# An audio tower's fused kernel: the residual kept in the PSUM bank of the tokens, and the bias rows taken off TensorE

### What does this kernel compute?

```python
# x: (32, 750, 8); PATCH 16, STRIDE 8 -> 92 tokens per sequence, D = 128, E = 256
h = patches @ W + b                                  # token projection
z = _layernorm(h)
norm = jnp.linalg.norm(z, axis=-1, keepdims=True) * H ** (-0.5)
xn = z / jnp.maximum(norm, EPS) * ln_g
act = jax.nn.silu(xn @ uv_w.T + uv_b)                # u, v (256 each), base (128)
base = _rope(base[:, :, None, :] * gamma + beta)     # q, k
qk = jnp.einsum('bsd,btd->bst', q, k) + w_bias[idx]
kernel = jnp.square(jax.nn.relu(qk / SQRT_S))
out = (u * jnp.einsum('bst,bte->bse', kernel, v)) @ o_w.T + o_b + z
h = h + out
h = h + ffn_fp8(_layernorm(h), weight)               # scales from the largest magnitudes of all of it
```

### What does the change do?

The residual is written into the tokens' own bank in place of `h2` (save the last group). The output product accumulates onto it, with no bias row of its own, and `join` becomes that bank plus the output bias, which is loaded as a tile of 128 equal rows. When a join has read a bank, VectorE copies the token bias into it, and the tokens of groups 4 to 7 accumulate onto that. The banks are dealt anew: four for tokens, two as the ring, and two (`kv_ps`) that serve the kernel-times-value products, and between them the scores and both kinds of transposes. The token transposes move between the two value halves, the high and low parts come earlier in the steps of ScalarE and VectorE, the scores' bias is added ahead of the second statistics, and the weight's largest magnitude is found in step 2 in place of the start.

```diff
-            return (ring[1], kv_ps[0], so_ps)[i][:, 0:UV_PART[i][1] - UV_PART[i][0]]
+            return (ring[1], kv_ps[0], tok_ps[3])[i][:, 0:UV_PART[i][1] - UV_PART[i][0]]
...
         def tokens_bank(g):
 
-            return kv_ps[1] if g.n == 2 else h_ps[g.par] if g.n < 2 else h_ps[(g.n + 1) % 2]
+            return tok_ps[g.n % 4]
 
         def scores_bank(g):
 
-
-            return h_ps[g.n % 2] if g.late() else so_ps
-
-        def swapped_bank(g):
-
-            return kv_ps[0] if g.first() else scores_bank(g)
+            return tok_ps[0] if g.last() else kv_ps[0]
 
         def out_bank(j):
 
-            return (so_ps, h_ps[0], h_ps[1])[j]
+            return (ring[0], tok_ps[0], tok_ps[3])[j]
 
         def yT_bank(g):
 
-            return so_ps if g.last() else tr_ps
+            return ring[0] if g.last() else kv_ps[1] if g.n < G - 3 else tok_ps[1]
...
             load_x(Group(0, 2))
-            sp.dma_start(wffn[:, :], ffn_w).then_inc(ffnw_in, 16)
             load_x(Group(0, 3))
             sp.dma_start(biasT[:, :], bias_t).then_inc(bias_in, 16)
             sp.dma_start(wo[:, :, :], o_t.rearrange("(c p) d -> p c d", p=128)).then_inc(wo_in, 16)
+            sp.dma_start(obias[:, :], o_rows).then_inc(obias_in, 16)
+            sp.dma_start(tbias[:, :], t_rows).then_inc(tbias_in, 16)
+            sp.dma_start(wffn[:, :], ffn_w).then_inc(ffnw_in, 16)
...
-                    if g.late():
-                        pe.wait_ge(res_ready, min(g.n + 2, G))
+                    if g.last():
+                        pe.wait_ge(swp_silu, 2)
                     else:
-                        wait(pe, h2_ready, g.n)
+                        wait(pe, prod_ready, 2 * g.n - 1)
+                    if g.n == WEIGHT_STEP + 1:
+                        pe.wait_ge(wmax_read, 1)
                     wait(pe, rope_ready, 2 * (g.n + 1))
                     for b in range(GB):
                         last = mm(per_batch(scores_bank(g)[0:S, :], b), per_batch(kT[g.par], b), per_batch(qT[g.par], b),
...
-                    if (g + 3).there():
-                        wait(pe, low_ready, g.n + 4)
+                    if g.last():
+                        pe.wait_ge(h2_ready, G)
+                    elif g.n < G - 3:
+                        wait(pe, low_ready, min(g.n + 4, G))
                     else:
-                        wait(pe, low_ready, G)
-                        if g.last():
-                            pe.wait_ge(h2_ready, G)
-                        else:
-                            wait(pe, yT_ready, g.n)
+                        pe.wait_ge(h2_ready, G - 2)
+                        wait(pe, yT_ready, g.n)
                     for j, t0 in enumerate(TILE):
                         last = nc.tensor.transpose(yT_bank(g)[:, t0:t0 + 128], yn[g.par][:, j, :], ident)
                     last.then_inc(yt_ready, 1)
...
-                pe.wait_ge(h2_ready, g.n)
+                pe.wait_ge(silu_done, 5 * G)
...
-                        pe.wait_ge(wuvl_ready, 3)
+                        pe.wait_ge(wuvl_ready, 1)
...
-                    if g.n in (3, 4):
-                        before = {3: 0, 4: 1}[g.n]
-                        pe.wait_ge(xn_ready, before + 1)
-                        pe.wait_ge(res_ready, before + 1)
-                    else:
-                        wait(pe, res_ready, g.n - 1 if g.n > 4 else 0)
+                    if g.n == 3:
+                        pe.wait_ge(wuvl_ready, 3)
...
+            def tokens_onto_bias(g):
+                if g.there():
+                    ps = tokens_bank(g)
+                    pe.wait_ge(bias_laid, g.n - 3)
+                    wait(pe, x_in[g.n % 4], 16 * (g.n // 4 + 1))
+                    for j, t0 in enumerate(TILE):
+                        last = mm(ps[:, j * D:(j + 1) * D], xT[g.n % 4][:, t0:t0 + 128], wtok[:, :],
+                                  start=False, stop=(j == NT - 1), skip_group_check=True)
+                    last.then_inc(h_ready, 1)
+
+            def transpose_tokens(g):
+                if g.there():
+                    wait(pe, xn_ready, g.n + 1)
+                    wait(pe, yT_ready, g.n - 3)
+                    for j, t0 in enumerate(TILE):
+                        last = nc.tensor.transpose(kv_ps[1][:, t0:t0 + 128], xn[g.par][:, j, :], ident)
+                    last.then_inc(xt_ready, 1)
...
-                        pe.wait_ge(res_ready, g.n)
-                    split_product(swapped_bank(g)[:, 0:T], (wswp[:, 0, :], wswp[:, 1, :]),
+                        pe.wait_ge(h2_ready, G - 3)
+                    split_product(scores_bank(g)[:, 0:T], (wswp[:, 0, :], wswp[:, 1, :]),
                                   (xnTh[g.par][:, :], xnTl[g.par][:, :]), True, True).then_inc(swp_ready, 1)
...
-                if k.n != -1:
+                if k.n > 0:
+                    tokens_onto_bias(k + 3)
+                elif k.n != -1:
                     tokens(k + 3)
...
+                    else:
+                        pe.wait_ge(wuvl_ready, 2)
                     for half in range(2):
+                        if half == 1:
+                            transpose_tokens(k + 2)
                         ps = ring_use(g, 1 + half)
                         if g.first():
                             mm(ps[0:S, :].rearrange("p (b e) -> p b e", b=2), ones2[:, 0:S],
...
                                                  b2 == 0 and not g.first(), b2 == 1)
                         last.then_inc(ring_ready, 1)
...
-                if g.there():
-
...
-                    for j, t0 in enumerate(TILE):
-                        last = nc.tensor.transpose(tr_ps[:, t0:t0 + 128], xn[g.par][:, j, :], ident)
-                    last.then_inc(xt_ready, 1)
-                    if g.c == 0:
-                        centre(1)
-                        centre(2)
-                        keep_clock(ring[0], FILL[2])
-                if isinstance(k.n, int) and k.n == -1:
-                    pe.wait_ge(wmax_part, 1)
-                    pe.wait_ge(swp_silu, 1)
-                    spread(kv_ps[0], wmag).then_inc(wmax_all, 1)
+                if g.first():
+                    tokens(g + 2)
+                    pe.wait_ge(uv_in, 16)
+                    pe.wait_ge(rows_ready, 1)
+                    pe.wait_ge(uvrow_ready, 1)
+                    pe.wait_ge(unit_ready, 1)
+                    pe.wait_ge(centring_ready, 1)
+                    centre(0)
+                    pe.wait_ge(con_in, 16)
+                    transpose_tokens(g)
+                    centre(1)
+                    centre(2)
+                    keep_clock(ring[0], FILL[2])
                 g = k
                 if g.there():
 
...
                     wait(pe, prod_ready, 2 * g.n)
                     wait(pe, kern_ready, g.n + 1)
                     for c in range(2):
-                        if g.first() and c == 1:
-                            pe.wait_ge(xn_ready, 3)
-                            pe.wait_ge(res_ready, 3)
+                        if c == 1:
+                            wait(pe, low_ready, min(g.n + 3, G))
+                            wait(pe, yT_ready, min(g.n - 1, G - 3))
                         for b in range(GB):
                             last = mm(per_batch(kv_ps[c], b), vv[g.par][:, b, c * 128:(c + 1) * 128],
...
+                    if not g.first():
+                        pe.wait_ge(wuvl_ready, 3)
                     for c in range(2):
                         project_features(g, 3 + c, c * 128)
+                if k.n == WEIGHT_STEP:
+                    pe.wait_ge(wmax_part, 1)
+                    pe.wait_ge(prod_ready, 2 * k.n + 1)
+                    spread(kv_ps[0], wmag).then_inc(wmax_all, 1)
                 g = k
                 if g.there():
 
                     if g.c == 0:
                         pe.wait_ge(wo_in, 16)
-                    wait(pe, kern_ready, g.n + 1)
-                    if g.late():
-                        pe.wait_ge(h2_ready, g.n)
                 if g.last():
                     output_by_tile(g)
                 elif g.there():
-                    to = so_ps[:, 0:NT * D].rearrange("p (j d) -> p j d", j=NT)
-                    mm(to, ones2[:, :], row2[:, R_OB:R_OB + D].unsqueeze(1).to_broadcast([128, NT, D]),
-                       start=True, stop=False)
+
+                    pe.wait_ge(res_ready, g.n + 1)
+                    ps = tokens_bank(g)
                     for c in range(2):
                         wait(pe, prod_ready, 2 * g.n + c + 1)
                         for j, t0 in enumerate(TILE):
-                            last = mm(so_ps[:, j * D:(j + 1) * D], prod[g.par][:, c, t0:t0 + 128], wo[:, c, :],
-                                      start=False, stop=(j == NT - 1 and c == 1))
+                            last = mm(ps[:, j * D:(j + 1) * D], prod[g.par][:, c, t0:t0 + 128], wo[:, c, :],
+                                      start=False, stop=(j == NT - 1 and c == 1), skip_group_check=True)
```

(85 more changed lines are left out.)

### Where does the old version spend its time?

How to read it: one execution, slowest core, us unless ns; L and a number is a source line. 1 busy time by engine, 2 the same in 40 slices (tenths; PEclk the granted TensorE clock), 3 DMA queues, 4 the chain that set the end, 5 groups by cost and what they waited for, 6 DMA issues and landing times. The chain is left out here.

```text
span 99.9 us, 2060 instructions
## 1 busy us (share of the span) xinstructions
PE 89.1 (89%) x663; PEld 80.2 (80%) x663; DVE 82.6 (83%) x282; ACT 63.6 (64%) x148; POOL 52.5 (53%) x62
## 2 busy tenths in 40 slices
PE   5982999799899999999999999899899999949950
PEld 2571898689799999999999999799799985628830
DVE  5699989699986986999698699489999987799930
ACT  3725878584384788499399758966836115897630
POOL 1587593308069838938975993891729154000000
PEclk9999999999999999999999999999999999999999
DMA  2970000041041005004201100300000000002694
GB/s 56 331 231 2 0 0 3 0 99 58 0 97 54 3 12 144 2 0 87 70 3 37 42 0 0 75 7 0 0 0 0 0 7 3 0 0 57 180 261 105
DMA packets 6332, 5.06 MB, mean 51 GB/s; under 512 B 817, under 2 KB 6193, under 8 KB 6322
## 3 DMA queue, kind: packets, MB, share of 16 engines
q1 hardware_dynamic: 5904, 4.74, 17.6%
q10 hardware_dynamic: 418, 0.20, 0.8%
HBM read 2.30 MB, written 1.51 MB: 38 GB/s over the span
## 5 line engine op out<-in xcount | busy, mean ns | idle before, releaser
L537 PE MATMUL bank<-kern,vv 92*128 92x92 f32 x128 | 15.6, 275 | 0.9 <-ACT kern L656 0.9
L537 PEld LDWEIGHTS bank<-kern,vv 92*128 92x128 f32 x128 | 14.9, 192 | 1.5 <-issue 1.5
L809 POOL TENSOR_TENSOR pcos<-base,con 128x368 f32<-128x368 f32 x8 | 7.8, 972 | 14.3 <-ACT base L635 14.3
L837 POOL TENSOR_SCALAR yn<-h,mv,rr 128x128 f32<-128x128 f32 x18 | 14.1, 798 | 1.0 <-POOL rr L827 1.0
L962 DVE SCALAR_TENSOR_TENSOR prod<-bank,uT 128x368 f32<-128x368 f32 x16 | 8.5, 534 | 5.2 <-PE bank L537 5.2
L635 ACT ACTIVATE uT<-bank 128x368 f32<-128x368 f32 x14 | 6.4, 475 | 9.2 <-PE bank L341 9.1
L827 POOL TENSOR_TENSOR rr<-powin,expo 128x3 f32<-128x3 f32 x8 | 7.2, 899 | 7.9 <-DVE powin L1009 7.9
L854 POOL TENSOR_TENSOR rr<-powin,expo 128x6 f32<-128x6 f32 x7 | 9.4, 1337 | 2.2 <-DVE powin L1099 2.2
L566 PE MATMUL bank<-wo,prod 128*128 128x128 f32 x84 | 10.5, 274 | 0.0
L566 PEld LDWEIGHTS bank<-wo,prod 128*128 128x128 f32 x84 | 10.4, 191 | 0.0
L635 ACT ACTIVATE vv<-bank 92x512 f32<-92x512 f32 x16 | 9.1, 588 | 0.9 <-PE bank L341 0.7
(11 more groups left out here) (156 smaller groups left out, 243.2 us busy)
## 6 DMA issues: line engine op xcount, KB each, us to landing
xT<-patches SPq DMA_DIRECT2D x8, 184.0 KB, 2.9
bswp<-base SPq DMA_DIRECT2D x12, 92.0 KB, 2.2
out<-h SPq DMA_DIRECT2D x7, 128.0 KB, 1.9
wuv<-uv_t SPq DMA_DIRECT2D x1, 320.0 KB, 3.2
out<-h SPq DMA_DIRECT2D x1, 224.0 KB, 2.6
out<-h SPq DMA_DIRECT2D x2, 112.0 KB, 2.6
con<-consts SPq DMA_DIRECT2D x1, 156.0 KB, 3.6
wo<-o_t SPq DMA_DIRECT2D x1, 128.0 KB, 3.1
```

The costliest lines, as they stand in the source:

```text
L537: last = mm(per_batch(kv_ps[c], b), vv[g.par][:, b, c * 128:(c + 1) * 128], per_batch(kern[g.par], b), start=True, stop=True)
L837: last = nc.gpsimd.tensor_scalar(yn[g.par][:, j, :], h2[:, (g.n * NT + j) * D:(g.n * NT + j + 1) * D], mv2[g.par][:, j, 0:1], rr2[g.par][: ...
```

### How long did it take before?

| | |
|---|---|
| time, median of 3 runs | 101.25 us (101.24 to 101.42) |
| the profiled execution | 101.74 us, its span 99.9 us |
| PE busy | 89.1 us (89%), 663 matmuls |
| VectorE (DVE) busy | 82.6 us (83%) |
| ScalarE (ACT) busy | 63.6 us (64%) |
| GpSimd (POOL) busy | 52.5 us (53%) |
| granted TensorE clock | full, in all 40 slices |

### What was expected?

The prediction took TensorE to bound the kernel in steps 1 to 6, at 8.53 us a step. Its terms summed as 101.25 - 2.2 + 0.3 = 99.4 us, range 98.3 to 101.2.

### Did it help?

The kernel now needs 9.7% more time.

The changed kernel takes 111.28 us (median of 4 runs, 110.87 to 112.64); the kernel before took 101.33 us beside it. The ratio is 1.097 (95% interval 1.094 to 1.100). The profiled execution has a span of 109.4 us, 99.9 before. The 112.64 us is a slow run, and the ratio leaves it out.

What follows compares the result with a forecast made beforehand.

Steps and rivals of the forecast that it cites:

- The starts count: 2.2 us removed from TensorE.: On TensorE: seven output-bias matmuls at 0.17 us and four token-bias matmuls at 0.26 us removed, saving 2.2 us.
- VectorE goes from 7.3 to 7.8 us, under 8.1.: VectorE in a step: the token-bias copy, about 0.47 us, raises busy starts from 7.3 to 7.8, under TensorE's 8.1 us.
- The strongest way to slower: the second kv product waits for the low bits, 0.5 us in seven steps, 102.6 us.: Shared kv bank: second kv product waits for low bits, 0.5 us in seven steps, ending at 102.6 us; slower 0.14.
- Given back at the start: 0.6 us, less 0.3 for the weight maximum.: At the start: group 3's tokens wait for third low weights behind two rotations, costing 0.6 us; removed weight maximum returns 0.3.

### Why was the prediction wrong?

I had forecast 99.4 us, range 98.3 to 101.2, with 0.80 for faster. The kernel became slower by 10 us, to 111.3. The main cause is order, not work: the change put VectorE's new and moved operations into two loops that then took 9.9 and 9.5 us a step where TensorE had needed 8.53, and put a bank that TensorE needs at the start behind two rotations. Three moves in VectorE's queue, with all work left as it is, brought 111.3 to 102.5 us: the gains (two small operations that make offset and factor of the normalised tokens) ahead of the join, the low bits (what the high part of the transposed tokens leaves over) ahead of a rotation, and at the start the third low weights before the second half rotation.

**"The starts count: 2.2 us removed from TensorE."** The work did go: 652 matmuls, not 663, and the output product starts right behind what stood ahead of the bias row. But a matmul's hold is only saved where TensorE is what the step ends on. Before, it was busy for 8.53 of 8.53 us of a step; after, for 36.3 of the 40.1 us of four steps. Even with the three orders mended the step is 8.8 us. The gain is nowhere seen.

**"VectorE goes from 7.3 to 7.8 us, under 8.1."** This is the step that failed, and it failed in two ways. The copy cost about what I said (0.58 us more from the join to what follows, 0.47 forecast). But a sum of busy time says nothing of what stands ahead of what. There was a loop from the join over second statistics, GpSimd's power, normalised output and sines, and VectorE's rotations and maximum back to the join. Before, it took 8.53 us, only 0.36 of them idle, so that it needed about 8.2 us by itself (an estimate from these times), although VectorE stood idle for 0.90 us elsewhere in the step. The copy, put ahead of the statistics, lengthened it. Second, the copy moved the gains onto GpSimd's cosine product: a 0.16 us operation on three or six values took 0.88 to 0.94 us in three steps. In one step 0.66 us for the copy, 0.76 for the held gains and 0.22 on GpSimd and behind it, less 0.29 as the wait for TensorE's scores went, make the 8.53 into 9.88. I read VectorE's idle time ahead of the kv product and the scores, 0.90 and 0.32 us, as room for anything; the first was room only for what hangs on that product, and the second was all that the loop had. With only the gains put ahead of the join, the copy kept, the kernel took 106.9 us, 4.4 us less.

**"The strongest way to slower: the second kv product waits for the low bits, 0.5 us in seven steps, 102.6 us."** By its own terms the sum is 102.9 (99.4 and 7 x 0.5). The mechanism was right, and its size was wrong: TensorE waited 3.6 us there, in five steps, but by this wait the whole head of VectorE's step (join, copy, gains, scores' bias, statistics, rotation, low bits) became part of TensorE's loop, and a step grew by more than the wait. The low bits put ahead of the rotation, and nothing else, gave 106.9 us, though the other loop shortened a little in that run as well. With the other loop cut, by making the sines ahead of the normalised output and the maximum one step later, the time did not fall at all (112.3 us; the moved maximum put 0.46 us into the loop over the low bits), and the low bits earlier on top of that gave 107.4. I should have given this the main place, since each step's chain could be added up from the rows: high part, low bits, kv product.

**"Given back at the start: 0.6 us, less 0.3 for the weight maximum."** Mis-sized: 3.96 us were lost by the base product of group 2. The scores of group 0 started at 21.09, not 18.85 us (2.24 us). TensorE stood idle for 2.13 us ahead of the tokens of group 3, its granted clock was then 0.50 from 20.2 to 22.9 us, the lower of its two levels, 1.2 GHz, and the first kv wait of 1.15 us stood in the same step. With the third low weights made before the second half rotation the clock stayed at 1.00, group 2 came 2.96 us earlier, and the kernel took 107.9 us.

**What I left out: the clock.** After 1.00 us of idle time near 55 us the clock fell a second time, to 0.52 from 57.4 to 60.8 us, and that step took 11.38 us; in the run with only the low weights moved the same step, at full clock, took 9.78, 1.6 us less. The step behind it took 8.98 us against 9.82, so over both it is 0.8 us. The page TensorE: Matmul & The Clock Gate of the Trainium skill (Part 1) has the same two levels, and puts them down to how busy TensorE has been recently; the trace agrees in the levels, and both falls came behind idle times, of 2.13 and 1.00 us. Not each idle time brought one: none came behind the 1.15 us ahead of 26.64. The falls are not the main cause: the run with the low weights moved, at full clock over its whole span, was still 6 us above the kernel before.

**What stays open.** The single moves don't add up to shares: gains, low bits, low weights and the copy's removal each gave 3.4 to 4.4 us alone, while the first three of them together gave 8.7. Each of them alone also took the low clock near 57 us away, and such a sum counts that 0.8 us (an estimate from the two steps above) again each time; the rest of the overlap is not taken apart, as they act on the same two loops. That the shared bank itself, with all orders as before, would cost nothing was not tried, as the eight banks leave none for the transposes alone. The mended kernel is 1.0% above the kernel before: its steps wait for the sines. With the copy out as well, the token bias a matmul again, it is still 0.5% above, though the copy's 0.58 us a step should have shortened the loop over the sines from 8.87 to 8.3 us: its steps are 8.74 us on average, and why they hardly fell is read only in part, from waits of VectorE for TensorE's scores in every second step.

### What carries over to other kernels?

- Before you take work off the busiest engine, add up each loop that leads from one step's operation back to the same one of the next step, over all engines and in the order of their queues. Here one needed about 8.2 us beside TensorE's 8.53; so of the 0.43 us that a step was to save on TensorE, at most 0.36 could come even with this loop left as it was (an estimate from the times above).
- Idle time of an engine has an address. Room ahead of an operation that waits for X takes only work that nobody in a full loop waits for; an operation of 0.56 us put at the head of the queue delays all that comes behind it.
- When two users come to share a bank, the first user's readers join the second user's chain. Put these readers as early in their queue as their data allow: the low bits' move alone gave 4.4 us here, a part of it by the shorter other loop and by the clock.

### What did the runs show of the hardware?

A small VectorE operation on SBUF data can be held for the rest of a GpSimd operation. GpSimd's cosine product ran from 31.30 to 32.26 us; VectorE's `nm<-mv,rr`, two SBUF inputs of six values a partition, started at 31.37 and ended at 32.29, 0.92 us, not 0.16. In a later step the same fell on `ra<-rr`, with one input, as the cosines ran from 51.06 to 52.05:

```profile
31.37 0.92 DVE L977 SCALAR_TENSOR_TENSOR nm<-mv,rr 128x6 f32<-128x6 f32 x1
...
51.14 0.94 DVE L971 TENSOR_SCALAR ra<-rr 128x3 f32<-128x3 f32 x1
```

With the gains ahead of the join, out of the cosines' way, both took 0.16 us. The page GPSIMD Engine Reference of the Trainium skill (section 8, Key points) says that GpSimd shares its SBUF interfaces with VectorE and contends with VectorE's instructions "in a 2-port perf mode or with two SBUF inputs"; the two operations held here are one with two SBUF inputs, with which the trace agrees, and one with a single fp32 SBUF source, of which no run shows whether it ran in such a mode. The scores' bias, which has a PSUM operand, started at 53.62 us within the cosine product of the kernel before (53.39 to 54.35) and took its usual 0.54 us. The rotation, whose inputs lie in SBUF, took 1.31 us, not 0.59, beside the sines in the run that had the sines and the low bits earlier and the maximum later:

```profile
41.92 1.31 DVE L992 SCALAR_TENSOR_TENSOR qT<-pcos,col,tq 128x368 f32<-128x368 f32 x1
...
41.87 0.96 POOL L839 TENSOR_TENSOR psin<-bswp,con 128x368 f32<-128x368 f32 x1
```

So a VectorE operation's time can depend on what GpSimd does at that moment: here a copy that delayed the gains by 0.58 us cost 0.7 to 0.8 us more.
